# Ten shared units behind the last sorted one, early rows and GpSimd's placing in a mixture-of-experts stage

**Profiler page.** The page is one execution under the profiler, slowest core; times in us unless marked ns, Lnnn a source line. Parts: engine busy times, 40 slices in busy tenths (PEclk is TensorE's granted clock), DMA queues, the critical chain, the costliest instruction groups (busy, mean ns, idle before and its releaser), DMA issues.

```text
span 2081.1 us, 57686 instructions
## 1 busy us (share of the span) xinstructions
PE 2007.5 (96%) x16164; PEld 1947.9 (94%) x16164; DVE 1869.5 (90%) x6148; ACT 1671.2 (80%) x4763; POOL 1521.8 (73%) x2552
## 2 busy tenths in 40 slices
PE   6999999999999999999999999999988999999994
PEld 6999999999999999999999999999978999999994
DVE  7999999999999999999999999999988688877766
ACT  6998898888888888888888888888876666655662
POOL 4555577888879797878888797978765666655536
PEclk9999999999999999999999999999999999999997
DMA  7777778877887787866656666666667899888876
GB/s 211 192 181 189 180 203 213 216 209 207 212 214 212 207 213 210 217 172 165 168 160 174 165 168 161 165 175 160 165 195 241 293 314 314 309 287 285 289 242 205
DMA packets 252736, 439.99 MB, mean 211 GB/s; under 512 B 35600, under 2 KB 145680, under 8 KB 252432
## 3 DMA queue, kind: packets, MB, share of 16 engines
q1 hardware_dynamic: 227856, 369.17, 63.3%
q0 software_dynamic: 24576, 67.14, 9.9%
HBM read 133.40 MB, written 135.00 MB: 129 GB/s over the span
## 4 chain that ended last, share of the span: by engine, by line
PE 67%; DVE 21%; issue 6%; ACT 3%; POOL 2%; DMA 1%; SPq 0%; DVEq 0%; POOLq 0%; ACTq 0%
PE pj L115 9%; PE pj L117 8%; PE pj L116 8%; PE pT L999 7%; PE pV L1012 7%; DVE E L1240 5%; PE epG L115 4%; PE epG L117 4%; PE epG L116 4%; PE epT L1752 3%; PE pS L988 3%; PE pS L989 3%; DVE PT_lo L1259 3%; DVE att_sum L1250 2%; DVE qk_sp L1207 2%
## 5 line engine op out<-in xcount | busy, mean ns | idle before, releaser
L885 POOL TENSOR_SCALAR E<-E,rinv 128x256 f32<-128x256 f32 x1024 | 480.7, 479 | 242.5 <-DVE rinv L1215 230.9
L1080 ACT ACTIVATE E<-E,negmax 128x256 f32<-128x256 f32 x1024 | 509.1, 503 | 2.9 <-DVE negmax L1240 1.6
L1240 DVE CUSTOM_DVE_ANT_0 E<-pS,m_in 128x256 f32<-128x256 f32 x1024 | 386.2, 414 | 14.8 <-PE pS L989 12.5
L1715 POOL DMA_INDIRECT block<-expert_rows,slot x256 | 244.8, 956 | 170.0 <-PE epY L117 126.2
L1259 DVE TENSOR_TENSOR PT_lo<-pT,PT_hi 128x512 fp32r<-128x512 f32 x512 | 350.0, 684 | 8.7 <-ACT PT_hi L1098 0.7
L1098 ACT ACTIVATE PT_hi<-pT 128x512 fp32r<-128x512 f32 x512 | 304.6, 595 | 8.0 <-PE pT L999 0.6
L999 PE MATMUL pT<-ident,E 128*128 128x128 f32 x2048 | 306.3, 272 | 0.0
L1012 PE MATMUL pV<-PT_hi,V 128*128 128x256 f32 x1024 | 285.4, 301 | 5.5 <-DVE PT_lo L1259 5.5
L988 PE MATMUL pS<-qk_st 128*128 128x256 f32 x1024 | 267.7, 283 | 6.6 <-DMA qk_st<-qk_sp 6.5
L989 PE MATMUL pS<-qk_st,qk_sp 128*128 128x256 f32 x1024 | 266.8, 282 | 0.0
L1012 PE MATMUL pV<-PT_lo,V 128*128 128x256 f32 x1024 | 265.9, 282 | 0.0
(11 more groups left out here) (318 smaller groups left out, 6788.5 us busy)
## 6 DMA issues: line engine op xcount, KB each, us to landing
qk_st<-qk_sp SPq DMA_DIRECT2D x512, 192.0 KB, 3.0
qk_st<-qk_sp SPq DMA_DIRECT2D x512, 128.0 KB, 3.2
sorted_rows<-qk_st SPq DMA_DIRECT2D x144, 256.0 KB
xg<-sorted_rows SPq DMA_DIRECT2D x72, 512.0 KB, 5.7
expert_rows<-block SPq DMA_DIRECT2D x72, 512.0 KB
x_in<-in_x SPq DMA_DIRECT2D x32, 256.0 KB, 4.5
c_in<-in_ctxT SPq DMA_DIRECT2D x32, 256.0 KB, 3.9
m_in<-in_mask SPq DMA_DIRECT2D x32, 256.0 KB
```

Source lines behind the costliest of these rows:

```text
L885: last = pool.tensor_scalar(e[:, t, :], e[:, t, :], rinv[:, r, t:t + 1], 1.0, ALU.mult, ALU.mult)
L1080: last = act.activation(E[r][:, t, :], E[r][:, t, :], ACT.Exp, bias=negmax[:, r, t:t + 1], scale=-1.0, accum_out=rowsum[:, r, t:t + 1])
L1240: last = dve.tensor_tensor_reduce(out=E[r][:, t, :], in0=pS[g % 2][:, t, :], in1=m_in.tile(b)[:, t, :], scale=-1.0, scalar=BIG, op0=ALU.ad ...
```

**Starting point.**

| what | before |
|---|---|
| median of three runs | 2086.3 us (2086.21 to 2087.83) |
| profiled execution | 2082.96 us, its span 2081.1 us, mean granted clock 0.992 |
| busy: TensorE, VectorE, ScalarE, GpSimd | 96%, 90%, 80%, 73% of the span |
| 1540 to 1560 us: TensorE, VectorE, GpSimd busy; granted clock | 14.11, 13.45, 6.79 of 20 us; 0.91 |
| 1560 to 1580 us | 14.33, 18.87, 15.10 of 20 us; 0.91 |
| 1580 to 1600 us | 18.16, 18.25, 6.36 of 20 us; 0.91 |
| 1700 to 1750 us | 50.00, 42.72, 34.40 of 50 us; 1.00 |
| 2020 to 2040 us | 20.00, 15.26, 13.36 of 20 us; 1.00 |
| 2040 to 2060 us | 14.26, 17.52, 14.78 of 20 us; 0.99 |
| 2060 to 2082 us | 0.00, 8.02, 11.49 of 22 us; 0.50 |

**Reference program.**

```python
x = x + attention(layernorm(x), ctx, ctx, mask, Wq, Wk, Wv, Wo, 16)      # 16 heads of 64
xt = layernorm(x)
scores = sigmoid(xt @ gate_w.T)
idx = top_k(scores + gate_b, 4)
w = scores[idx] / sum(scores[idx]) * 2.5
y = sum over the four chosen e: w_e * (silu_and_mul(xt @ w13[e].T) @ w2[e].T)
y = y + silu_and_mul(xt @ w13_s.T) @ w2_s.T                              # the shared expert
x = x + y
```

**Patch.** The rows of the first three dense units are loaded while attention still runs, two of them into buffers of its input ring that it no longer needs. Placing set 14 moves from VectorE to GpSimd, two places a step from step 1; set 15 is placed by VectorE three places a step instead of four, and begins five steps later. The weights are split over 12 steps instead of 10. The last batch's dense unit moves from place 5 to place 8. Ten dense units stand behind the last sorted one instead of five. Sums have 12 buffers instead of 7, five more of them in buffers that serve something else before; the gathers have three buffers instead of four. A tile's gathers are spread over 1.2 steps only when they start at U or later, whatever the set. TensorE waits for the last readers of two PSUM banks before it writes its first two transposed units.

```diff
@@ Shared
-        self.rows = Ring(sb, sem, "rows", 3, [P, S // P, D], F32)
+        self.rows = Ring(sb, sem, "rows", 5, [P, S // P, D], F32)
@@ emit_attention: x_in0 and x_in1 are rows 3 and 4
+        shared.banks_read = [(s_pjfree, max(n for n in number.values() if n % 2 == i) + 1) for i in range(2)]
@@ emit_attention, SyncE, in the last batch
                     sp.wait_ge(s_pj, number[("xT", B - 1)] + 1)
-                    sp.dma_start(xn[:, :, :], shared.xn_rows[0].rearrange("(p t) d -> p t d", p=P)).then_inc(shared.s_first_rows, DMA)
+                    sp.dma_start(xn[:, :, :], shared.xn_rows[0].rearrange("(p t) d -> p t d", p=P)).then_inc(shared.s_first_rows[0], DMA)
+                    for n in range(2):
+                        kept = B - x_in.size + n
+                        sp.wait_ge(s_x2out[n], DMA * (kept // x_in.size + 1))
+                        sp.wait_ge(s_xn2, NT * (kept + 1))
+                        sp.dma_start(x_in.tile(n)[:, :, :], shared.xn_rows[n + 1].rearrange("(p t) d -> p t d", p=P)).then_inc(
+                            shared.s_first_rows[n + 1], DMA)
@@ emit_experts
-    PARKED, LATE_AT = [0, 1, 2, LAST], 5
+    PARKED, LATE_AT = [0, 1, 2, LAST], 8
-    ENDING = 5
+    ENDING = 10
-    CHOOSE_AT = LATE_AT + 1
+    SPLIT_STEPS = 12
+    CHOOSE_AT = SPLIT_STEPS - 1
-    LATE_PLACES = 4
+    LATE_PLACES, POOL_PLACES = 3, 2
+    POOL_STEPS = -(-router.PLACE_STEPS // POOL_PLACES)
-        take = LAST_STEPS if s == SETS - 1 else TILE_STEPS
+        take = LAST_STEPS if start >= U else TILE_STEPS
-    NACC = 7
+    NACC, LATER, IN_BLOCKS = 12, 3, 4
+    LATER_FROM = max(scatter_at) + 3
-        weights_at.setdefault(e * 10 // N_EXP - 1, []).append(e)
+        weights_at.setdefault(e * SPLIT_STEPS // N_EXP - 1, []).append(e)
-        x_ln = [shared.rows.tile(2), sb("x_ln3", [P, NT, D])] + [shared.rows.tile(n) for n in range(2)]
+        x_ln = [shared.rows.tile(n) for n in (2, 3, 4, 0)]
-        NCB = 4
+        NCB = 3
@@ emit_experts, GpSimd's steps
+                at = i - LATE_RANKS[SETS - 2] - 1
+                if 0 <= at < POOL_STEPS:
+                    if at == 0:
+                        pool.wait_ge(s_placed, 1)
+                    for k in range(POOL_PLACES * at, min(POOL_PLACES * (at + 1), router.PLACE_STEPS)):
+                        router.place(pool, router.placing, SETS - 2, k)
@@ emit_experts, TensorE's transposition of a unit
                 if w >= 2:
                     pe.wait_ge(s_xlo, w - 1)
+                else:
+                    pe.wait_ge(*shared.banks_read[w])
@@ emit_experts, VectorE's steps
-                if is_last(i + 5):
+                if is_last(i + 7):
                     statistics()
-                    if 0 < i - at <= LATE_STEPS:
+                    if s == SETS - 1 and 0 < i - at <= LATE_STEPS:
```

More of the change, by code:

```diff
@@ L163, in __init__ @@
         self.sw2 = [w[:, 0, 512:512 + D] for w in self.wv]
-        self.s_first_rows, self.s_sw, self.s_swhi, self.s_swlo = (sem(n) for n in ("s_first_rows", "s_sw", "s_swhi", "s_swlo"))
+        self.s_sw, self.s_swhi, self.s_swlo = (sem(n) for n in ("s_sw", "s_swhi", "s_swlo"))
+        self.s_first_rows = [sem(f"s_first_rows{n}") for n in range(3)]
         self.s_rows_out = [sem(f"s_rows_out{i}") for i in range(4)]
@@ L531, in emit_attention, with x_tile @@
         ident = shared.ident
-        x_in = Ring(sb, sem, "x_in", 4, [P, NT, D], F32)
+        def x_tile(name, shape, dt):
+            return {"x_in0": shared.rows.tile(3), "x_in1": shared.rows.tile(4)}.get(name) or sb(name, shape, dt)
+        x_in = Ring(x_tile, sem, "x_in", 4, [P, NT, D], F32)
         c_in = Ring(sb, sem, "c_in", 2, [P, NK, S], F32)
@@ L1351, in emit_experts @@
         if b // SET_BATCHES in LATE_RANKS:
-            at = max(at, LATE_RANKS[b // SET_BATCHES] + LATE_STEPS + 2)
+            at = max(at, LATE_RANKS[b // SET_BATCHES] + (LATE_STEPS if b // SET_BATCHES == SETS - 1 else POOL_STEPS) + 2)
         if b != LAST:
@@ L1399, in emit_experts @@
         held = shared.raw_slot(e)
-        again_at.setdefault(held * 10 // N_EXP, []).append((e, held))
+        again_at.setdefault(held * SPLIT_STEPS // N_EXP, []).append((e, held))
     SET = SETS - 1
@@ L1444, in emit_experts @@
         sw13, sw2 = shared.sw13, shared.sw2
-        x_ln = [shared.rows.tile(2), sb("x_ln3", [P, NT, D])] + [shared.rows.tile(n) for n in range(2)]
+        x_ln = [shared.rows.tile(n) for n in (2, 3, 4, 0)]
         NLN = len(x_ln)
-        s_xln = [shared.s_first_rows] + [sem(f"e_xln{n}") for n in range(1, NLN)]
+        READY = len(shared.s_first_rows)
+        s_xln = shared.s_first_rows + [sem(f"e_xln{n}") for n in range(READY, NLN)]
         xn_last = sb("xn_last", [P, NT, D])
@@ L1452, in emit_experts @@
         acc_of, acc_turn = [], []
-        free_at = {n: n - NACC - 100 if n >= 2 else -100 for n in range(NACC)}
+        free_at = {n: LATER_FROM if n >= NACC - LATER else SPLIT_STEPS + 1 if n < IN_BLOCKS else n - NACC - 100 for n in range(NACC)}
         for load, store, kind, b in uses:
@@ L1459, in emit_experts @@
         blocks = shared.blocks
-        acc = [blocks[7][:, n * NT * D:(n + 1) * NT * D].rearrange("p (t d) -> p t d", d=D) for n in range(2)]
-        acc += [sb(f"acc{n}", [P, NT, D]) for n in range(2, NACC)]
-        s_accin, s_accout = [sem(f"e_accin{n}") for n in range(NACC)], [sem(f"e_accout{n}") for n in range(NACC)]
+        acc = [blocks[7 - n // 2 * 4][:, n % 2 * NT * D:(n % 2 + 1) * NT * D].rearrange("p (t d) -> p t d", d=D) for n in range(IN_BLOCKS)]
+        KEPT_ROWS = NACC - LATER - 1
+        acc += [sb(f"acc{n}", [P, NT, D]) for n in range(IN_BLOCKS, KEPT_ROWS)] + [shared.rows.tile(1)]
+        OWN = NACC - LATER - 2
+        s_accin, s_accout = [sem(f"e_accin{n}") for n in range(OWN)], [sem(f"e_accout{n}") for n in range(OWN)]
+        s_accin[2:2], s_accout[2:2] = [shared.s_gate, shared.s_sw], [shared.s_rows_out[LATER], shared.s_ident]
         NXG = 3
@@ L1475, in emit_experts @@
         s_yst = [sem(f"e_yst{n}") for n in range(NYS)]
-        NCB = 4
+        NCB = 3
         cbuf = [blocks[n].rearrange("p (j d) -> p j d", d=D) for n in range(NCB)]
         s_cg = [sem(f"e_cg{n}") for n in range(NCB)]
-        x_last = xg[NXG - 1][:, 0:NT, :]
         to_scatter = [sb(f"to_scatter{n}", [P, NT, D]) for n in range(2)]
+        x_last = to_scatter[1]
+        acc += [xn_last] + to_scatter
+        s_accin += [s_xlast] + s_toscat
+        s_accout += shared.s_rows_out[0:LATER]
+        stored = DMA * B // len(shared.s_rows_out)
+        loaded_before = [0, 0, 3 * DMA, 2 * DMA] + [0] * (OWN - 2) + [DMA] + [DMA * len(range(scattered + n, LAST, 2)) for n in range(2)]
+        stored_before = [0, 0, stored, DMA] + [0] * (OWN - 2) + [stored] * LATER
+        assert len(acc) == NACC and LATER_FROM > LATE_AT
         st6, mv = sb("est", [P, NT, 6]), sb("emv", [P, NT, 2])
@@ L1554, in acc_here @@
         def acc_here(eng, use):
-            eng.wait_ge(s_accin[acc_of[use]], DMA * (acc_turn[use] + 1))
+            n = acc_of[use]
+            eng.wait_ge(s_accin[n], loaded_before[n] + DMA * (acc_turn[use] + 1))
         def attention_done(eng):
@@ L1573, in load_last, with xn_stored @@
                 sp.dma_start(x_last[:, :, :], rows_of(x2[LAST])).then_inc(s_xlast, DMA)
+            def xn_stored(b):
+                sp.wait_ge(shared.s_xnout[b % 2], DMA * (b // 2 + 1))
             def load_dense(b):
@@ L1578, in load_dense @@
                     sp.wait_ge(s_T, worked(at_dense[before_last[m - NLN]]) + 1)
-                if m in (2, 3):
-                    kept = EARLY - 1 - (EARLY - 1 - m) % 2
-                    sp.wait_ge(shared.s_xnout[m % 2], DMA * (kept // 2 + 1))
+                if m == READY:
+                    xn_stored(EARLY - 1 - (EARLY - 1) % 2)
                 sp.wait_ge(shared.s_xnout[b % 2], DMA * (b // 2 + 1))
@@ L1586, in load_acc @@
                 kind, b = uses[use][2:]
-                if acc_of[use] < 2 and acc_turn[use] == 0:
+                if acc_of[use] < IN_BLOCKS and acc_turn[use] == 0:
                     sp.wait_ge(s_w13lo, N_EXP)
                     sp.wait_ge(s_w2lo, N_EXP)
+                if acc_of[use] >= NACC - LATER and acc_turn[use] == 0:
+                    for b2 in (LAST - 1, LAST):
+                        shared.scattered_here(sp, b2)
+                    sp.wait_ge(s_T, worked(at_dense[LAST]) + 1)
+                if acc_of[use] == KEPT_ROWS and acc_turn[use] == 0:
+                    xn_stored(EARLY - 1 - EARLY % 2)
                 if acc_turn[use]:
-                    sp.wait_ge(s_accout[acc_of[use]], DMA * acc_turn[use])
+                    sp.wait_ge(s_accout[acc_of[use]], stored_before[acc_of[use]] + DMA * acc_turn[use])
                 summed = use_of.get((PARK, b)) if kind == SUM else None
                 if summed is not None:
-                    sp.wait_ge(s_accout[acc_of[summed]], DMA * (acc_turn[summed] + 1))
```

(16 more changed lines are left out.)

**Forecast.** TensorE was taken to bound the expert stage except at its two ends; 2 (early rows) + 9 (VectorE's relief) + 10 (the end) = 21 us off 2086.3 gave 2065 us, between 2055 and 2076.

**Effect.** Change in run time: -0.99%.

The changed kernel takes 2066.66 us (median of four runs, 2063.44 to 2067.65) against 2086.26 us before: 19.6 us less by the medians; the ratio estimated from all runs is 0.9901, 95% interval 0.9889 to 0.9913, that is some 18 to 23 us. Its profiled execution took 2066.34 us, with a span of 2064.5 us and a mean granted clock of 0.995. The profiled execution before took 2082.96 us, 3.3 us less than its median, so the two traces differ by 16.6 us and not by 19.6.

The account below looks back on a forecast made before the run.

Parts of the forecast that it names:

- The middle is not moved: Middle of the expert stage: TensorE's steps follow without a gap, 2.8 us apart, and nothing the change moves lies there.
- The end, 12 us less 2: Stage's end: ten shared units let the last gathers end 8 us behind TensorE instead of 20; VectorE takes 2 back.
- VectorE's fuller steps: Last shared steps: VectorE has about 3.2 us of work in each against TensorE's 2.55, costing 2 us.
- Early rows, 2 us: Stage's start: TensorE no longer waits for the second batch's rows, a 2.71 us transfer; 2 us gained.
- VectorE's relief in the first steps, 9 us of 14: Third to twelfth transposition: set 14's placing leaves full VectorE, splits spread, set 15's choice moves later; 9 of 14 us gained.
- The rival, three gather buffers for four: Gathers wait for the sum three tiles before: 0.6 us on 64 tiles, 38 us lost, 2103 us; unlikely, slower given 0.04.

**Why the prediction was right in its sum and off in its parts.**

The main cause of the 19.6 us is the end of the expert stage. Before, five shared units stood behind the last sorted one, the last set's 16 gathers began 3 us before TensorE's last product ended, and 23.6 us passed between that product and the end. With ten units they begin 15.2 us before it and 12.0 us pass. With five units put back alone, 23.6 us passed again and the kernel took 2074.84 us, 9.0 us of the gain lost. The other half, some 8 to 11 us, lies in the expert stage's first seventeen units; which of the edits brought how much of it the runs don't settle.

**The middle is not moved: right.** From the seventeenth unit's transposition to the last one's it took 439.7 us before and 439.8 after.

**The end, 12 us less 2: right in its mechanism, 1.3 us too low.** The forecast took TensorE's end before at 2054, which is its busy time without the gaps; its last product ended at 2057.5, after gaps of 3.3 us. It began the last set's gathers at 2053.3; the first of the 16 is the one at 2054.5. It put their start in the changed kernel 12 us before TensorE's end and their end 8 us behind; they began 15.2 us before it, and the last was issued 4.2 us behind it instead of 16.4. The 2 us that VectorE's fuller steps were to cost were not lost: from the last transposition to the last product it took 13.8 us before and 14.1 after. TensorE stood for 3.3 us there in both kernels; what it waited for, the profile doesn't name.

**Early rows, 2 us: right about the wait, too high about its worth.** The first three units took 2.4 us less. With the rows loaded after attention again, and nothing else undone, 2.2 us came back, but only 0.7 us of the time was lost, less than the runs can tell from nothing. That the steps behind made the rest good is not shown: they took 1.2 us less than in the changed kernel, and 0.6 more than in the kernel with five units at the end, whose first steps are the changed kernel's.

**VectorE's relief in the first steps, 9 us of 14: the term that was mis-sized.** The forecast counted nine steps from 1553.9 to 1592.9; the row at 1592.9 is the thirteenth transposition, so it was ten steps, and 11 us above TensorE's own pace, not 14. Nor do its 9 us come out of its own figures: nine steps at 2.9 us would take 26 us, 13 less. Of these 11, 6.1 us were gained (38.8 to 32.7 us). The step that failed is that only VectorE's amount of work bounds these steps. In the changed kernel VectorE waited 2.1 us for its first sum, a transfer of 4.51 us that SyncE issued behind weight loads; before, the same load went out at the same time, but VectorE came to that sum only at 1577.45 and found it there. SyncE's waits for the splits from 1552 to 1592 us (us in total, times, longest) were:

```profile
SPq L1595 <- POOL w_lo L1714: 6.4, 3, 3.2
SPq L183 <- DVE w_lo L1971: 2.7, 3, 1.5
```

Both are waits to reload weight buffers once they are split, and everything behind them in the queue waits as well; 3.5 and 1.9 us of them stood ahead of the sum's load. GpSimd's splits were themselves late by 2.2 us, for which GpSimd waited for the last batch's statistics. TensorE then stood for 2.03 us, and its products were 0.21 us apart until near 1578.6 instead of 0.12: the granted clock was at half, 0.91 in the mean of 1560 to 1580 us. The Trainium skill, in "TensorE: Matmul & The Clock Gate" (section "What's actually happening"), has the gate at one of two clocks, full or half; the trace agrees in that the spacing of the products, 0.12 and 0.21 us, shows two levels and no third. With the sums' loads put three steps earlier alone, both waits were gone, the third to the twelfth unit took 26.2 us instead of 29.9, the clock stayed at 1.00 and the kernel took 2062.06 us. Of the 3.7 us, 1.9 remain against the kernel with five units at the end, which had the wait but no half clock.

**What made up the gain at the start.** The forecast gave it to the placing of set 14 above all. Put back on VectorE alone, it cost 2.8 us from the third to the twelfth unit and 2.5 us of the gain. With the last batch's unit and the choice for set 15 put back to place 5 and step 6 the first seventeen units took 3.1 us more and 3.6 us of the gain went; but GpSimd then waited 7.1 us ahead of all its splits, where before the change it had split four weights first, so this isn't what the old places had cost. Twelve steps for the splits instead of ten gave nothing: with ten, the kernel took 2063.49 us. Over the first seventeen units the placing, the places and the early rows cost 3.1, 3.1 and 1.0 us of 8.1 against the changed kernel, and 5.0, 5.0 and 2.8 of 10.0 against the one with five units at the end, whose first steps are the same. They were not undone together, so the division stays open. Part of it is the clock, for which the forecast had no term: before, all three stretches of 20 us from 1540 to 1600 us had a granted clock of 0.91 in the mean, afterwards one. From 1574.9 to 1578.6 us the half clock cost about 1.6 us, an estimate from products 0.21 instead of 0.12 us apart; no run changes the clock alone.

**The rival, three gather buffers for four: rightly held unlikely.** GpSimd's gathers waited for VectorE's sums once in earnest, 4.8 us at 1846.7; five more such waits were of 0.3 us, the distance between two gathers anyway. Before, there was no such wait. It didn't reach TensorE, whose middle took 439.8 us against 439.7, nor the end.

So the sum, 21 us against 19.6, was nearer than its terms, which is luck in part, one term too high and one too low: 11 us at the start were 8.1, 10 at the end were 11.3 (11.6 less 0.3 that the last products took longer). The traces differ by 2.8 us less than these two together, as attention took that much longer in the changed kernel's execution; whether that is the change or chance is not shown.

**What to carry to other kernels.**

Where a serial tail (here gathers of 1.25 us each) can only begin when the last unit of one kind is done, put enough units of the other kind behind that one to cover it, and count the cover from the trace's own end of the bounding engine. When work moves off a full engine, look at what the engine it moves to releases: a queue that is worked in order passes one late release on to every transfer behind it, so loads that wait for nobody belong ahead of those that do. A late load can stand unseen in the trace before, as long as the engine that needs it is later still.

**What the hardware showed that was not expected.**

In the changed kernel TensorE waited 1.25 us ahead of the transposition at 1570.8, for ScalarE's normalised rows of the last batch, and 2.03 us ahead of the one at 1574.9, behind the late sum, with products between the two; from 1574.9 until near 1578.6 these were 0.21 us apart, at the lower of its two clocks (1.2 GHz of 2.4). Waits as short as these had not been expected to cost the clock as well. They don't always: in the kernel with five units at the end they were 1.24 and 1.39 us, and the clock stayed at 1.00.

VectorE's splits of the same size took 766 ns in the mean before and 814 after, single ones 680 to 1090 ns after it; GpSimd's splits went from 793 to 861 ns. The Trainium skill's "SBUF — State Buffer" (section "SBUF: two separate sides") says that a VectorE operation with two SBUF inputs and a GpSimd operation that reads SBUF keep one another out for their whole length. These two traces agree in the direction, as GpSimd was busy for 34.1 us of 1560 to 1600 after and 21.5 before, but they don't show which operation held which, and the other runs don't follow GpSimd's busy time: with set 14 placed on VectorE it was 23.9 us and the mean 814 ns, with the sums loaded early 34.0 us and 763 ns. The cause stays open.
